# Later experts and paced row transfers in a convolution and mixture-of-experts kernel

## The chip, the cores and the metric

The kernel runs on one core of one Trainium2 chip. The metric is the device time of one execution in microseconds (us); lower is better.

## The reference

For an input `x` of shape (4, 56, 56, 128), in float32:

```python
x = x + conv(layernorm(x))        # involution: a 7x7 kernel made per pixel from x itself, 16 groups
t = x.reshape(4, 56 * 56, 128)
t = t + experts(layernorm(t))     # 8 experts, top 2 of a softmax gate, exact gelu, hidden size 256
out = t.reshape(4, 56, 56, 128)
```

`conv` reduces 128 channels to 32, normalizes, applies a relu and makes 16 x 49 kernel values for each pixel, which weigh the 7x7 patch around it. `experts` sends each token through its two chosen experts, `gelu(t @ W1 + b1) @ W2 + b2`, and adds the two results, each times its gate probability.

## The kernel before

The image is cut into seven bands of 8 rows (`NC`), over all four images: 1792 tokens, held as 16 columns of 112 partitions. All engines walk one common list of **beats**, 64 for a band; a stretch n is the beats 64n to 64n + 63, and "beat 38 of stretch 3" is offset o = 38 in it. Each engine has its own program, written out by beat, and runs it in order; only semaphores hold the engines together. So a beat is a place in a program, not a time: SyncE (SP), which issues most DMAs, and GpSimd (POOL) run ahead until a wait stops them.

In stretch n, TensorE makes the kernel values (`kernels`, L1151, two calls in every odd beat, counted by `kg_done`), ScalarE moves them to SBUF (`take_kernels`, L665), TensorE applies them to the patches (`apply`, L1185), VectorE masks the result (`take_conv`) and TensorE turns it back (`turn_back`); VectorE adds it to the band's rows `t_row` (`add_back`). Beside it the next rows are normalized (`rstd1` on POOL, L548), reduced (`turn_xn`, `reduce_channels`, the last in beat 41) and stored to a padded DRAM image (`put_xn`, L366, 28 DMAs, beats 8 and 45); windows of that image are loaded back (`load_window`, L383). At the end of the stretch the band is normalized again (`moments2` in beats 52 and 56, `rstd2` on POOL in beats 53 and 57, `apply2`) and its gate is computed (`turn_tn`, `gate`, `logits`). `turn_tn(n, 2)` in beat 62 waits in `misc_free` until VectorE has taken `logits(2n)`, which stands in VectorE's program at beat 62.

A band's way through the experts lies in the next two stretches:

- Beats 1 to 10 of stretch n + 1: softmax, top two and the row of each token in an expert-sorted list (`positions`).
- POOL scatters the 32 groups of rows to DRAM (`scatter`, L570): ten in beat 10, 22 in beat 24 after a wait for the convolution.
- SP loads the sorted rows (`load_rows`, L416) in nine groups of up to four tiles; the first two at `START - 2` once all 32 scatters have landed, group g + 2 at visit 4g + 1.
- From beat `START` = 40 on, 36 **visits** go over 35 tiles of 128 rows, 9 visits in 16 beats (`VISITS`), so that they end in beat 38 of stretch n + 2. In a visit TensorE turns a pair of tiles (`turn_pair`, L1246, each second visit; pair p at visit 2p - 2, the first pair of a band at visit 35 of the band before), and does one `first_product` (L1255) and one `second_product` (L1265); ScalarE does the gelu; VectorE does `put_y` (L988) and `stage` (L979). SP stores four tiles at a time (`store_rows`, L424, group k - 1 at visit 4k + 1).
- POOL gathers the results (`gather`, L584) in beats 43 to 61 of stretch n + 2 into eight slots `got`; VectorE adds them (`mix`, L1000) three beats later (`MIX_LAG`). A gather waits until the slot's last row is mixed.
- `store_out` (L405, 8 DMAs) waits for the band's 32 mixes, at beat 2 of stretch n + 3; `load_t` (L397, 8 DMAs, beat 3) waits until that store has landed, since bands n and n + 3 share a `t_row`.

After beat 448 there is no convolution left: bands 5 and 6 finish their experts, and band 6 its gathers, alone.

SP's program within one beat has this order: windows and `put_xn` first, then the first rows of a band, then what belongs to a visit, then `store_out` and `load_t`:

```python
                    if o == 8 and 2 * n + 3 < UNITS:
                        put_xn(2 * n + 3)
...
                if visit(beat):
                    m, i = visit(beat)
                    if i % 4 == 1 and i // 4 + 2 < GROUPS:
                        load_rows(m, i // 4 + 2)
```

Of the kernel before, what the change touches and what calls it, by code (L numbers as in the profile page):

```python
# [14 lines left out]
def metaformer_kernel(nc, x, w_reduce, gamma, beta, mean, var, w_span, b_span,  # L15
# [11 lines left out]
    NC = H // 8  # L27
    PW = W // 8
    STRIPS = 4
# [3 lines left out]
    COLS = STRIPS * B  # L33
    QUADS = 4
    STEPS = STRIPS * QUADS
# [12 lines left out]
    ROW = HID + HID + 2 + C  # L48
    SLOTS = NT + 1
    BEATS = 16 * QUADS  # L50
    START = 40
    VISITS = (0, 1, 2, 4, 6, 8, 10, 12, 14)
    PAIRS = (NT + 1) // 2

    SCATTER = {10: range(0, 10), 24: range(10, 2 * COLS)}
    GATHER = (43, 62)

    def part(m, count, total):

# [2 lines left out]
    def visit(beat):  # L62

        n, o = divmod(beat - BEATS - START, BEATS)
        if not 0 <= n < NC or beat % 16 not in VISITS:
            return None
        return n, sum(1 for b in range(o) if (START + b) % 16 in VISITS)

# [8 lines left out]
    def rows_moved(o, span):  # L77

        lo, hi = span
        if not lo <= o < hi:  # L80
            return range(0)
        return range(part(o - lo, hi - lo, 2 * COLS), part(o - lo + 1, hi - lo, 2 * COLS))
# [6 lines left out]
    with ctx:  # L89
# [143 lines left out]
        kg_done = sem("kg_done")  # L233
        kb_act = sem("kb_act")
        main_done = sem("main_done")
# [107 lines left out]
        def _(sp):  # L343
# [128 lines left out]
            for u in range(3):  # L472
                put_xn(u, (1,))

            for beat in range(BEATS * (NC + 2) + 3):
                n, o = divmod(beat, BEATS)
                if n < NC:
                    if o == 0:
                        load_window(n, 1, 0)
                    if o == 8 and 2 * n + 3 < UNITS:  # L480
                        put_xn(2 * n + 3)
                    if o in (18, 20, 22):
                        load_window(n, 1, (o - 16) // 2)
                    if o == 21 and 2 * n + 4 < UNITS:
                        load_x(2 * n + 4)
                    if o == 24 and n + 1 < NC:
                        load_window(n + 1, 0, 0)
                    if n == 0 and o in (26, 30, 34, 38):
                        load_experts((o - 26) // 4)
                    if n == 0 and o == 27:  # L490
                        zero_rows()
                    if o == 45 and 2 * n + 4 < UNITS:
                        put_xn(2 * n + 4)
                    if o == 39 and 2 * n + 5 < UNITS:
                        load_x(2 * n + 5)
                    if o in (50, 52, 54) and n + 1 < NC:
                        load_window(n + 1, 0, (o - 48) // 2)
                if o == START - 2 and 0 <= n - 1 < NC:
                    load_rows(n - 1, 0)
                    load_rows(n - 1, 1)  # L500
# [4 lines that stand above are left out]
                    if i % 4 == 1 and i > 4:  # L505
                        store_rows(m, i // 4 - 1)
                    if i == SLOTS - 1:
                        store_rows(m, GROUPS - 1)
                if o == 2 and 0 <= n - 3 < NC:
                    store_out(n - 3)  # L510
                if o == 3 and 0 < n < NC:
                    load_t(n)
            for i in range(3):
                sp.wait_ge(out_stored[i], 16 * 8 * len(range(i, NC, 3)))
# [2 lines left out]
        def _(pool):  # L517
# [35 lines left out]
            def rstd2(v):  # L553
                pool.wait_ge(ve2_ready, v + 1)
                if v:
                    pool.wait_ge(tn_ready, 2 * v)
                else:
                    pool.wait_ge(xn_ready, 4)
                nc.gpsimd.tensor_tensor(rs2[:, :], ve2[:, :], minus_half[0:T, :], ALU.pow).then_inc(pow2_done, 1)
                pool.wait_ge(pow2_done, v + 1)  # L560
                nc.gpsimd.tensor_tensor(nb2[:, :], nm2[:, :], rs2[:, :], ALU.mult).then_inc(rstd2_ready, 1)
                pool.wait_ge(rstd2_ready, v + 1)

            def scatter(n, i):
                if i == 0:
# [5 lines left out]
                                        tn[:, c * C:(c + 1) * C], None) \  # L571
                    .then_inc(scattered, 16)

            def gather(n, i):
                c, k = divmod(i, 2)
                if i == 0:
                    total = GROUPS * (n + 1)
                    pool.wait_ge(y_stored[0], 16 * ((total + 1) // 2))
                    pool.wait_ge(y_stored[1], 16 * (total // 2))
                slot = i % 8  # L580
                use = 2 * COLS * n + i
                if use >= 8:
                    pool.wait_ge(mixed, use - 8 + 1)
                pool.indirect_dma_start(got[:, slot * C:(slot + 1) * C], None, yrows[n % 2],  # L584
                                        bass.IndirectOffsetOnAxis(ap=pos[n % 2][:, k * COLS + c:k * COLS + c + 1], axis=0)) \
                    .then_inc(got_row[slot], 16)
# [4 lines left out]
            pool.wait_ge(bn_pow, 1)  # L591
            for u in range(1, 4):
                rstd1(u)
            for beat in range(BEATS * (NC + 2)):
                n, o = divmod(beat, BEATS)
                if 0 <= n - 1 < NC:
                    if o == 24 and n < NC:
                        pool.wait_ge(main_done, STEPS * n + 2 * STRIPS)
                    for i in SCATTER.get(o, ()):
                        scatter(n - 1, i)  # L600
                if 0 <= n - 2 < NC:
                    for i in rows_moved(o, GATHER):
                        gather(n - 2, i)
                if n < NC:
                    if o == 33 and 2 * n + 4 < UNITS:
                        rstd1(2 * n + 4)
                    if o == 48 and 2 * n + 5 < UNITS:
                        rstd1(2 * n + 5)
                    if o == 53:
                        rstd2(2 * n)  # L610
                    if o == 57:
                        rstd2(2 * n + 1)


        @block.scalar
        def _(act):
# [127 lines left out]
            for beat in range(BEATS * (NC + 2)):  # L744
# [3 lines left out]
                if live and Q + 1 < QUADS * NC and j % 2:  # L748
                    take_kernels(Q + 1, j // 2)
                if beat == BEATS + START - 1:  # L750
                    take_pair(0, 0)
# [28 lines left out]
        def _(dve):  # L780
# [275 lines left out]
            for beat in range(BEATS * (NC + 3)):  # L1056
                n, o = divmod(beat, BEATS)
                Q, j = divmod(beat, 16)
                live = n < NC
                if beat == BEATS + START - 2:  # L1060
                    dve.wait_ge(expert_loaded, 16 * 6)
                    for i in range(4):
                        stage(0, i)
                if j == 0 and visit(beat):
                    expert_visit(*visit(beat))
                if live and j in ((12, 14) if o < 16 else (4, 8)):
                    add_back(Q, int(j in (8, 14)))
                if live and j in (0, 2, 4, 6):
                    take_conv(4 * Q + j // 2)
                if j and visit(beat):  # L1070
                    expert_visit(*visit(beat))
                if live:
                    for k in range(4):
                        if o == REDUCE[k] + 2 and 2 * n + 2 + k // 2 < UNITS:
                            feat_lo(2 * (2 * n + 2) + k)
                    if o in (26, 27) and 2 * n + 4 < UNITS:
                        moments1(2 * n + 4, (o - 26,))
                    if o in (45, 46) and 2 * n + 5 < UNITS:
                        moments1(2 * n + 5, (o - 45,))
                    if o in (52, 53):  # L1080
                        moments2(2 * n, (o - 52,))
                    if o in (56, 57):
                        moments2(2 * n + 1, (o - 56,))
                    if o == 62:
                        logits(2 * n)
                if 0 <= n - 1 < NC:
                    if o == 1:
                        logits(2 * n - 1)
                        soft_max(n - 1)
                    if o == 3:  # L1090
                        top_two(n - 1)
                        top_first(n - 1)
                    if o == 4:
                        top_second(n - 1)
                    if o == 5:
                        second_chosen(n - 1)
                        ranks(n - 1)
                    if o == 8:
                        places(n - 1)
                    if o == 9:  # L1100
                        positions(n - 1)
                    if o == 10:
                        experts_of_tiles(n - 1)
                m, at = divmod(beat - MIX_LAG, BEATS)
                if 0 <= m - 2 < NC:
                    for i in rows_moved(at, GATHER):
                        mix(m - 2, i)


        @block.tensor  # L1110
# [256 lines left out]
```

## Time and profile before

| what | value |
|---|---|
| three runs | 1164.34, 1166.27, 1181.52 us; median 1166.27 |
| the profiled execution | 1177.09 us, span 1175.3 us |
| TensorE busy, share of span | 902.5 us, 77% |
| VectorE, ScalarE, POOL busy | 496.6, 554.9, 493.5 us |
| mean granted TensorE clock | 0.838 |
| stretches 1 to 6 | 122.5, 135.0, 143.4, 142.5, 129.4, 128.8 us |
| from the end of stretch 6 | 197.1 us |

The trace is of one execution; its times count from the first instruction. A stretch is told from the trace by ScalarE's moves of kernel values (L665), one for each odd beat, eight ahead of the first beat. A granted clock of 1.00 is 2.4 GHz, 0.50 is 1.2 GHz. SP's and POOL's rows of DMAs show when these were issued; when one landed is seen by who waits for it.

### The profile page before, as it was taken

Reading aid. Unit: us, or ns where it says so; the run is one execution under the profiler, and the core shown is the slowest. Engines: PE = TensorE matmul, PEld = TensorE weight load, DVE = VectorE, ACT = ScalarE, POOL = GpSimd, SP = SyncE. Lnnn points to the kernel's source line nnn. Section 1 sums busy time; section 2 is a strip of 40 time slices with the busy share of each in tenths; the row PEclk is TensorE's granted clock in tenths of the full one; section 3 lists DMA queues with packets and bytes.
Section 4 is the critical chain, followed back from the end, with each engine's and each line's share of the span. In section 5 each row is a group of like instructions: output and inputs, shape, how many; then the busy total and the mean of one; then the engine's idle time right before and its main releaser. Section 6 shows DMA issues by size and latency. Waiting matters only on the chain. (4 is left out here: it accounts for less than half of the span.)

```text
span 1175.3 us, 29676 instructions
## 1 busy us (share of the span) xinstructions
PE 902.5 (77%) x11249; PEld 806.9 (69%) x11249; DVE 496.6 (42%) x1612; ACT 554.9 (47%) x1198; POOL 493.5 (42%) x536
## 2 busy tenths in 40 slices
PE   2578679889998979988699886998799785725720
PEld 1467568778887968877688776887689775714610
DVE  6112134225454545426364364544554264504422
ACT  4444443356665557555465555654655244402410
POOL 3000011541056551566325572375615562657145
PEclk9987666779999778989699898998899786857865
DMA  6647862725474463836538365554545223323312
GB/s 147 148 89 162 261 146 41 172 66 136 109 183 127 116 157 92 211 93 138 136 86 208 95 157 127 145 137 121 143 107 143 81 69 83 86 69 90 104 52 67
DMA packets 184077, 144.02 MB, mean 123 GB/s; under 512 B 65110, under 2 KB 169558, under 8 KB 183488
## 3 DMA queue, kind: packets, MB, share of 16 engines
q1 hardware_dynamic: 168114, 115.03, 39.7%
q0 software_dynamic: 14336, 25.72, 8.4%
q8 instruction: 90, 1.47, 0.6%
q10 hardware_dynamic: 1486, 1.38, 0.5%
q14 instruction: 51, 0.42, 0.1%
HBM read 89.70 MB, written 52.36 MB: 121 GB/s over the span
## 5 line engine op out<-in xcount | busy, mean ns | idle before, releaser
L570 POOL DMA_INDIRECT xrows<-tn,pos x224 | 218.9, 977 | 325.6 <-DVE pos L958 151.0
L1151 PE MATMUL kg<-rT,wk 98*112 98x112 f32 x1792 | 272.7, 316 | 33.2 <-ACT kb L665 27.6
L665 ACT ACTIVATE kb<-kg 112x896 f32<-112x896 f32 x224 | 205.4, 917 | 187.5 <-PE kg L1151 186.3
L584 POOL DMA_INDIRECT got<-yrows,pos x224 | 214.5, 957 | 163.2 <-issue 70.8
L1151 PEld LDWEIGHTS kg<-rT,wk 98*112 98x112 f32 x1792 | 236.9, 209 | 59.4 <-ACT kb L665 40.9
L715 ACT ACTIVATE hT<-hy,staged 128x128 f32<-128x128 f32 x490 | 152.6, 365 | 195.1 <-PE hy L1255 192.4
L1185 PE MATMUL e<-kb,win 112*32 112x64 f32 x6272 | 199.8, 291 | 13.0 <-ACT kb L665 7.1
L979 DVE COPY staged<-table 128x642 f32 x245 | 125.2, 511 | 189.9 <-DVE yo L988 175.1
L1185 PEld LDWEIGHTS e<-kb,win 112*32 112x32 f32 x6272 | 169.3, 129 | 34.3 <-issue 17.9
L1255 PE MATMUL hy<-xT,staged 128*128 128x128 f32 x980 | 178.0, 310 | 13.4 <-DVE yo L988 11.9
L1265 PE MATMUL hy<-staged,hT 128*128 128x128 f32 x980 | 168.4, 299 | 4.1 <-ACT xT L707 1.9
L1255 PEld LDWEIGHTS hy<-xT,staged 128*128 128x128 f32 x980 | 149.4, 217 | 28.3 <-DVE yo L988 16.9
L1265 PEld LDWEIGHTS hy<-staged,hT 128*128 128x128 f32 x980 | 145.1, 212 | 7.5 <-ACT hT L715 3.3
L988 DVE TENSOR_TENSOR yo<-hy,staged 128x128 f32<-128x128 f32 x245 | 70.2, 287 | 143.1 <-PE hy L1265 142.6
L828 DVE TENSOR_TENSOR conv<-e,group_mask 128x448 f32<-128x448 f32 x112 | 69.6, 622 | 139.1 <-PE e L1185 138.8
L1246 PE MATMUL hy<-ident,xin 128*128 128x128 f32 x245 | 58.8, 324 | 70.5 <-DMA xin<-xrows 53.5
L1000 DVE SCALAR_TENSOR_TENSOR t_row<-got,wt,t_row 112x128 f32<-112x128 f32 x224 | 75.5, 349 | 78.3 <-DMA got<-yrows,pos 73.8
L1246 PEld LDWEIGHTS hy<-ident,xin 128*128 128x128 f32 x245 | 30.2, 159 | 82.9 <-DMA xin<-xrows 54.8
L548 POOL TENSOR_TENSOR rs<-ve,minus_half 112x8 f32<-112x8 f32 x14 | 23.6, 1689 | 150.4 <-DVE ve L799 150.3
L1197 PE MATMUL back<-ident,conv 128*112 128x128 f32 x448 | 76.0, 296 | 13.6 <-DVE conv L828 13.6
L707 ACT ACTIVATE xT<-hy 128x256 f32<-128x256 f32 x126 | 47.9, 380 | 49.4 <-PE hy L1246 49.4
L1197 PEld LDWEIGHTS back<-ident,conv 128*112 128x112 f32 x448 | 52.5, 146 | 18.2 <-DVE conv L828 15.2
(113 smaller groups left out, 611.0 us busy)
## 6 DMA issues: line engine op xcount, KB each, us to landing
win<-xpad SPq DMA_DIRECT2D x56, 784.0 KB
xin<-xrows SPq DMA_DIRECT2D x56, 256.0 KB
yrows<-yo SPq DMA_DIRECT2D x56, 256.0 KB
t_row<-in_x_dram SPq DMA_DIRECT2D x64, 112.0 KB
xpad<-xs SPq DMA_DIRECT2D x240, 28.0 KB
out_dram<-t_row SPq DMA_DIRECT2D x56, 112.0 KB
xs<-in_x_dram SPq DMA_DIRECT2D x48, 112.0 KB
xrows<-tn SPq DMA_DIRECT2D x4, 896.0 KB, 13.7
```

What stands on the lines that cost most here:

```text
L570: pool.indirect_dma_start(xrows[n % 2], bass.IndirectOffsetOnAxis(ap=pos[n % 2][:, i:i + 1], axis=0), tn[:, c * C:(c + 1) * C], None) \
L584: pool.indirect_dma_start(got[:, slot * C:(slot + 1) * C], None, yrows[n % 2], bass.IndirectOffsetOnAxis(ap=pos[n % 2][:, k * COLS + c:k * ...
L665: act.activation(kb[:, lo:lo + 8 * PATCHES].rearrange("p (h k) -> p h k", h=2), kg[0:WIN, :].rearrange("p (h k) -> p h k", h=2)[:, :, 0:4 ...
L715: ins = act.activation(hT_at(n, i)[:, f * 128:(f + 1) * 128], h_at(i)[:, f * 128:(f + 1) * 128], ACT.Gelu, bias=staged_at(n, i)[:, 2 * HID ...
L979: dve.tensor_copy(staged_at(n, i)[:, :], table[:, bass.ds(at, ROW)]).then_inc(weights_in, 1)
L1000: dve.scalar_tensor_tensor(out=to, in0=got[:, (i % 8) * C:(i % 8 + 1) * C], scalar=wt[n % 2][:, k * COLS + c:k * COLS + c + 1], in1=to, op ...
L1151: mm = pe.matmul(kg_bank[j % 2][0:WIN, i * PATCHES:(i + 1) * PATCHES], wk[:, at:at + WIN], r[:, :, :, b4 + i], start=True, stop=True, skip ...
L1185: mm = pe.matmul(to, w[:, at:at + 32], rhs, start=True, stop=True, skip_group_check=True)
L1197: mm = pe.matmul(back[0:T, s * 128:(s + 1) * 128], conv[t % 2][:, x_ * T:(x_ + 1) * T], ident[:, :], is_transpose=True, start=(x_ == 0), s ...
L1246: mm = pe.transpose(turned_at(i)[:, h * 128:(h + 1) * 128], xin[k % 2][:, at:at + C], ident[:, :])
L1255: mm = pe.matmul(h_at(i)[:, f * 128:(f + 1) * 128], staged_at(n, i)[:, f * 128:(f + 1) * 128], xT_at(i // 2)[:, at:at + 128], start=True, ...
L1265: mm = pe.matmul(y_at(i), hT_at(n, i)[:, f * 128:(f + 1) * 128], staged_at(n, i)[:, HID + f * C:HID + (f + 1) * C], start=(f == 0), stop=( ...
```

## The change

`START` goes from 40 to 44, so that all visits come 4 beats later. The 32 scatters are spread evenly over beats 10 to 41, the gathers over beats 47 to 65, the last ones in the next stretch. A new wait, `keep_pace`, holds POOL in each odd beat with such transfers until TensorE has done the kernel values of this beat. `rstd2` stands ahead of the gathers of its beat. `store_out` and `load_t` go from beats 2 and 3 to 5 and 6, and the additions that need the first `t_row` from beats 12 and 14 to 14 and 15. `put_xn` stays in beats 8 and 45.

```diff
-    START = 40
+    START = 44
...
-    SCATTER = {10: range(0, 10), 24: range(10, 2 * COLS)}
-    GATHER = (43, 62)
+    SCATTER = (10, 42)
+    GATHER = (47, 66)
...
-                if o == 2 and 0 <= n - 3 < NC:
+                if o == 5 and 0 <= n - 3 < NC:
                     store_out(n - 3)
-                if o == 3 and 0 < n < NC:
+                if o == 6 and 0 < n < NC:
                     load_t(n)
...
+            def keep_pace(beat):
+
+                Q, j = divmod(beat, 16)
+                if j % 2 and Q + 1 < QUADS * NC:
+                    pool.wait_ge(kg_done, 16 * (Q + 1) + j + 1)
+
...
                 if 0 <= n - 1 < NC:
-                    if o == 24 and n < NC:
-                        pool.wait_ge(main_done, STEPS * n + 2 * STRIPS)
-                    for i in SCATTER.get(o, ()):
+                    if len(rows_moved(o, SCATTER)):
+                        keep_pace(beat)
+                    for i in rows_moved(o, SCATTER):
                         scatter(n - 1, i)
-                if 0 <= n - 2 < NC:
-                    for i in rows_moved(o, GATHER):
-                        gather(n - 2, i)
+                if n < NC and o == 53:
+                    rstd2(2 * n)
+                if n < NC and o == 57:
+                    rstd2(2 * n + 1)
+                for late in range(2):
+                    moved = rows_moved(o + BEATS * late, GATHER)
+                    if 0 <= n - 2 - late < NC and len(moved):
+                        keep_pace(beat)
+                        for i in moved:
+                            gather(n - 2 - late, i)
...
-                if live and j in ((12, 14) if o < 16 else (4, 8)):
-                    add_back(Q, int(j in (8, 14)))
+                if live and j in ((14, 15) if o < 16 else (4, 8)):
+                    add_back(Q, int(j in (8, 15)))
...
-                if 0 <= m - 2 < NC:
-                    for i in rows_moved(at, GATHER):
-                        mix(m - 2, i)
+                for late in range(2):
+                    if 0 <= m - 2 - late < NC:
+                        for i in rows_moved(at + BEATS * late, GATHER):
+                            mix(m - 2 - late, i)
```

## Rows read from the trace of the kernel before

**Rows 1.** The page's part 1: busy us, share of the span, instructions.
```profile
PE 902.5 (77%) x11249; PEld 806.9 (69%) x11249; DVE 496.6 (42%) x1612; ACT 554.9 (47%) x1198; POOL 493.5 (42%) x536
```

**Rows 2.** Stretches: stretch 3, and all after stretch 6.
```profile
core 0: us, PE busy (x) PEld busy (x) DVE busy (x) ACT busy (x) POOL busy (x), PEclk, DMA share, GB/s
...
434.10:577.50 143.40, 123.08 (x1609) 111.57 (x1608) 68.92 (x223) 78.54 (x172) 70.34 (x72) 0.87 0.55 134
...
978.20:1175.30 197.10, 91.97 (x542) 81.71 (x542) 70.98 (x216) 46.96 (x147) 94.97 (x98) 0.68 0.29 79
```

**Rows 3.** The waits: us in total, times, longest us.
```profile
PE hy L1246 <- DMA xin<-xrows: 53.5, 7, 23.2
...
PE misc L1210 <- issue: 36.2, 5, 8.6
```

**Rows 4.** Timeline: last scatter to first rows, stretch 3; then stretches 1 and 6.
```profile
511.45 0.94 POOL L570 DMA_INDIRECT xrows<-tn,pos  x1 [0.30 <-issue]
...
512.32 0.71 PE L1265 MATMUL hy<-staged,hT 128*128 128x128 f32 x4
...
514.44 0.91 SPq L416 DMA_DIRECT2D xin<-xrows  x2
...
517.64 0.69 PE L1246 MATMUL hy<-ident,xin 128*128 128x128 f32 x2 [4.60 <-DMA xin<-xrows]
...
252.54 0.69 PE L1246 MATMUL hy<-ident,xin 128*128 128x128 f32 x2 [5.69 <-DMA xin<-xrows]
...
927.86 0.69 PE L1246 MATMUL hy<-ident,xin 128*128 128x128 f32 x2 [6.85 <-DMA xin<-xrows]
```

**Rows 5.** Groups by line: the reduction that stands in beat 41.
```profile
L1136 PE MATMUL misc<-xnT,wred 128*96 128x448 f32 x52 | 33.6, 738 | 2.8 <-ACT xnT L640 2.8
```

**Rows 6.** Stretches at the lower clock after six waits for `xin`; columns of rows 2.
```profile
517.20:527.40 10.20, 9.76 (x45) 8.89 (x45) 0.49 (x2) 6.14 (x12) 5.79 (x7) 0.50 0.48 126
...
923.40:947.30 23.90, 19.44 (x144) 19.08 (x144) 4.84 (x13) 8.91 (x19) 10.10 (x12) 0.50 0.31 82
sum 81.80, PE 73.99 PEld 69.82 DVE 14.47 ACT 45.41 POOL 34.44; mean PE 12.33 PEld 11.64 DVE 2.41 ACT 7.57 POOL 5.74
```

**Rows 7.** Timeline, end of stretch 3: gathers, a mix, then TensorE in beat 62.
```profile
535.36 1.00 POOL L584 DMA_INDIRECT got<-yrows,pos  x1 [5.68 <-DVE t_row L1000]
...
565.28 1.02 POOL L584 DMA_INDIRECT got<-yrows,pos  x1 [0.51 <-POOL nb L561]
...
572.07 0.35 DVE L1000 SCALAR_TENSOR_TENSOR t_row<-got,wt,t_row 112x128 f32<-112x128 f32 x1 [2.35 <-DMA got<-yrows,pos]
...
574.22 0.98 PE L1210 MATMUL misc<-ident,tn 112*128 112x112 f32 x4 [8.42 <-issue]
```

**Rows 8.** Stretches at the lower clock around beat 62 of stretches 2 to 6.
```profile
sum 81.90, PE 60.79 PEld 57.88 DVE 27.70 ACT 32.17 POOL 19.84; mean PE 12.16 PEld 11.58 DVE 5.54 ACT 6.43 POOL 3.97
```

**Rows 9.** Timeline of SP's queue in the first beats of stretch 4.
```profile
581.16 4.01 SPq L405 DMA_DIRECT2D out_dram<-t_row  x8
587.19 3.81 SPq L397 DMA_DIRECT2D t_row<-in_x_dram  x8
...
603.91 13.20 SPq L366 DMA_DIRECT2D xpad<-xs  x28
617.15 0.38 SPq L416 DMA_DIRECT2D xin<-xrows  x1
```

**Rows 10.** Timeline, stretch 4: VectorE ends beat 4's softmax; TensorE's visit in beat 18.
```profile
598.71 0.29 DVE L902 TENSOR_TENSOR sc<-eq,ramp 112x128 f32<-112x128 f32 x1
...
619.05 0.44 PE L1246 MATMUL hy<-ident,xin 128*128 128x128 f32 x2
...
620.14 1.02 PE L1151 MATMUL kg<-rT,wk 98*112 98x112 f32 x8
```

**Rows 11.** Timeline, stretch 2: SP behind `put_xn`, and TensorE's visit in beat 18.
```profile
333.40 0.38 SPq L416 DMA_DIRECT2D xin<-xrows  x1
...
335.60 0.44 PE L1246 MATMUL hy<-ident,xin 128*128 128x128 f32 x2
```

More of the change, by code:

```diff
@@ L473, in _ @@
                 put_xn(u, (1,))
-            for beat in range(BEATS * (NC + 2) + 3):
+            for beat in range(BEATS * (NC + 2) + 6):
                 n, o = divmod(beat, BEATS)
@@ L593, in _ @@
                 rstd1(u)
-            for beat in range(BEATS * (NC + 2)):
+            for beat in range(BEATS * (NC + 3)):
                 n, o = divmod(beat, BEATS)
                 if 0 <= n - 1 < NC:
-                    if o == 24 and n < NC:
-                        pool.wait_ge(main_done, STEPS * n + 2 * STRIPS)
-                    for i in SCATTER.get(o, ()):
+                    if len(rows_moved(o, SCATTER)):
+                        keep_pace(beat)
+                    for i in rows_moved(o, SCATTER):
                         scatter(n - 1, i)
-                if 0 <= n - 2 < NC:
-                    for i in rows_moved(o, GATHER):
-                        gather(n - 2, i)
+                if n < NC and o == 53:
[8 more added lines that the diff above has]
+                            gather(n - 2 - late, i)
                 if n < NC:
@@ L608, in _ @@
                         rstd1(2 * n + 5)
[L609 to L612, printed above, removed]
         @block.scalar
```

## The prediction

> **What bounds the kernel now.** I read the page's busy shares first, then busy time by stretch, then the waits, then the timeline around the two longest ones. TensorE is the busiest engine with 902.5 us, 77% of the span [rows 1]. Stretch 3 is one of the long ones: 143.4 us of which TensorE is busy 123.1, so 20 us are idle, and the granted clock is 0.87 [rows 2]. The waits name two places [rows 3]. The first is the wait for `xin`, 53.5 us in seven times, 23.2 of it after the last convolution. The second is `turn_tn` behind an unnamed releaser ("issue"), 36.2 us in five times.
>
> The first wait in detail [rows 4]: POOL issues the last scatter of a band at 511.45, SP the load of the sorted rows at 514.44, and TensorE starts `turn_pair` at 517.64: 6.2 us from one to the other. TensorE had ended the last visit at 513.0, so it stands 4.6 us. It costs more than that: from 517.2 on the granted clock is 0.50, the lower level (1.2 GHz), for 10.2 us [rows 6]. Six such stretches, one behind each wait of this kind in stretches 1 to 6, sum to 81.8 us with TensorE busy for 74.0; at the upper level that work would take half, so each wait costs another 74.0 / 2 / 6 = 6.2 us.
>
> The second wait is in beat 62 [rows 7]. `turn_tn(n, 2)` needs `logits(2n)`, which stands in VectorE's program behind 27 mixes; the 27th gather was issued at 565.28 and mixed at 572.07, and TensorE, idle for 8.42 us, went on at 574.22. POOL worked without a pause from 535.36 to 565.28 on 18 gathers and three reciprocal roots. So TensorE waits for POOL's rate there. Five lower-clock stretches around this place hold 60.8 us of TensorE work [rows 8], which is 30.4 us lost to the clock.
>
> **The change part by part.**
>
> *Scatters.* The last one now stands in beat 41 and waits for that beat's kernel values, the visit that needs the rows in beat 42. So the wait doesn't go, it changes its cause from POOL's rate to the pace. After beat 41's kernel values TensorE has `reduce_channels`, two matmuls of 0.74 [rows 5], and one second product of 0.7 [rows 4], 2.2 us; the rows still need 6.2. It stands 4.0 us instead of 4.6, in four stretches: -2.4. In stretch 1 there are no visits yet and the turn stands behind beat 43, so 1.5 and one more pair of kernels (1.0, rows 10): 3.7 against 5.69, -2.0. In stretch 6 there is no reduction: 5.5 against 6.85, -1.3. Together about -6 us, and the lower clock behind each wait stays. The bounds: nothing gained, and -30 if all six waits (53.5 less 23.2) went [rows 3].
>
> *Visits 4 beats later.* 2.25 visits of 1.1 us each (619.05 to 620.14 [rows 10]) move from beside the convolution to behind it, where TensorE is busy 92 of 197 us [rows 2] and band 6's experts wait 23.2 us for their own scatters anyway [rows 3]: -2.5 us. If they are not hidden there, 0.
>
> *Gathers.* Ahead of `logits` in beat 62 there are now 21 mixes (gathers of beats 47 to 58, 32 over 19 beats), not 27. But eight of the 27 gathers were issued long before, and 18 after the first mix in beat 46 had freed a slot, before the 27th. Now all start in beat 47: 20 before the 21st, with the same three roots, two of them moved ahead of their beat's gathers. A gather takes POOL 0.94 + 0.30 = 1.24 us [rows 4], so the roots cost 29.9 - 18 x 1.24 = 7.6, and the 21st is issued 20 x 1.24 + 7.6 = 32.4 us after the first, against 29.9 from the restart [rows 7]. The new start in beat 47 comes a little before that restart, which followed VectorE's beat 46. I take the two as equal: 0 us. Bounds: +2.5 in each of five stretches, +12; and -36.2 [rows 3] - 30.4 [rows 8] = -67 if the wait vanished.
>
> *`rstd2` first, pace waits.* Behind `keep_pace` on POOL are only transfers and roots of the same beats; POOL is behind the beats from 48 on by the sum above, so the pace seldom holds it: 0. If it did, it is in the +12.
>
> *`store_out` and `load_t` 3 beats later, visits' loads 4 beats later.* Here SP's queue has to be followed, and I find the largest term. Before, `load_rows` of group 6 (visit 17) stood in beat 6, ahead of `put_xn` in beat 8. Now visit 17 stands in beat 10, behind it. `put_xn` issues 28 DMAs, 13.2 us of SP's time [rows 9]. Moreover `store_out` now waits for the last mix in beat 4. In stretch 4's times VectorE ends its work of beat 4 at 599.0 [rows 10], a mix of 0.35 [rows 7] makes 599.4. Store and load hold SP for 587.19 + 3.81 - 581.16 = 9.8 us [rows 9], to 609.2, where `put_xn` had started at 603.91. It ends at 622.4, the load of group 6 is issued there, and 3.2 us later (514.44 to 517.64 [rows 4]) the rows are in: 625.7. TensorE needs them in visit 22, beat 18, which it reached at 619.05 [rows 10]. A new wait of 6.7 us. SP's store of expert results of visit 17 is behind the same queue and holds VectorE's `put_y` in visit 21 until about the same time, so it is no second term. This happens in stretches 3, 4 and 5: there both `store_out` and `put_xn` exist. With the clock behind it each costs 6.7 + 6.2 = 12.9, three 38.7 us. In stretch 2 there is no store ahead; group 6 is issued where `put_xn` ended, 333.40, lands at 336.6, and TensorE came at 335.60 [rows 11]: 1.0 us. `put_xn` in beat 45 now stands ahead of group 2 (visit 1, beat 46), but that is needed only in beat 54: nine beats of 143.4 / 64 = 2.2 us [rows 2] make 20 us, against 13.2 + 3.2 = 16.4: 0, at worst 2 us in each of three stretches.
>
> The Trainium skill, "DMA: Bandwidth & Descriptors", section "Issuing engines are not separate DMA queues", calls the sequencer's time to initiate a DMA usually small relative to the DMA itself. By that rule it would hardly matter behind which transfers a load is issued. The row speaks against it here: 13.20 us for 28 issues on SP [rows 9].
>
> *After the last beat.* Up to six mixes of 0.35 us now stand among the softmax steps of band 6: +2 us.
>
> **Sum.** -6 - 2.5 + 38.7 + 1.0 + 2 = +33 us. On the profiled execution, 1177.1 us around a span of 1175.3, this is 1210. That execution lies 10.8 us above the median of the three runs, 1166.3; against the median the forecast is 1199 us, 2.8% slower.
>
> **Rivals.**
>
> 1. *SP's order costs nothing.* If the issue of 28 DMAs shrinks where SP doesn't wait for data, or beats 5 to 17 take TensorE 7 us longer than in the trace, group 6 arrives in time. For it: only 6.7 us have to be found. Against it: `put_xn` took 13.2 us with its data ready. Then -6 - 2.5 + 2 = -6.5, 1160 us.
> 2. *The wait in beat 62 goes.* Mechanism: `logits` needs six mixes fewer, and POOL starts with free slots in beat 47. If the 21st row is mixed before TensorE reaches beat 62, all five waits and the lower clock behind them go: 33 - 67 = -34, 1132 us, faster by 2.9%. It decides where POOL's 32.4 us become shorter than TensorE's way from beat 47 to 62. Against it: POOL has no pause in [rows 7], and all its work of this stretch still stands there.
> 3. *Both get worse.* Pacing makes each gather start later beside window loads; VectorE then waits longer and the second root too: +12; and the lower clock behind the new waits lasts as long as the longest here, 23.9 us instead of 13.6 on average [rows 6], +5 for each of three. Then about 1226 us.
> 4. *The pace does nothing* (POOL is already behind) is no case of its own: the places on SP remain.
>
> **How the numbers follow.** The forecast, a new wait in beat 18 in three stretches, gets 0.50 and 1185 to 1213; rival 1 gets 0.22; rival 2 0.10; rival 3 0.18. A measurement tells about 2% from no change: 1143 and 1190. Rival 2 is faster: 0.10. Rival 1 and the low end of the forecast (0.08) are within 2%: 0.30. The rest is slower: 0.60. The range leaves out rival 2 and the top of rival 3: 1153 to 1226.
>
> **What would show it.** In the changed profile the SP queue shows 28 `xpad` issues, then the `xin` issue, and behind it a wait of TensorE's L1246 for `xin` of 6 to 8 us in beat 18 of stretches 3 to 5, some 1 us in stretch 2, none in 6; the sum of waits for `xin` rises from 53.5 to about 70 us, in ten or eleven times. The wait in beat 42 stays at 4 to 6 us, the one in beat 62 at 5 to 11. I am wrong if the new wait is missing, or if `turn_tn`'s 36.2 us fall below 15.

## The result and the profile after

The changed kernel takes 1205.52 us (median of ten runs, 1200.2 to 1214.12), the kernel before in the same comparison 1167.89 us: a ratio of 1.0329, 95% interval 1.0289 to 1.037. It is slower by 37.6 us, as forecast (1199, 1153 to 1226).

Busy time, part 1 of the page of the changed kernel; its span is 1204.4 us:

```profile
PE 901.1 (75%) x11249; PEld 808.6 (67%) x11249; DVE 497.3 (41%) x1612; ACT 556.3 (46%) x1198; POOL 494.1 (41%) x536
```

No engine's busy time is more than 1.4 us above that in [rows 1]. Span less TensorE's busy time ("not busy" below) is 1204.4 - 901.1 = 303.3 us against 1175.3 - 902.5 = 272.8: the 29 us between the two profiled executions are all time in which TensorE stands. That pair hides a part, though: the profiled execution before lies 9 us above its median, and the three profiles of that kernel (two are in experiments 9 and 10) have 272 to 274 us not busy with busy times from 878 to 903. At the median its busy time would then be about 893 us (an estimate: 1167.9, less 1.8 us around the span, less 273), 8 less than the 901.1 after. So some 30 of the 37.6 us are standing and some 8, by this estimate, work at the lower clock. The waits after (us in total, times, longest us):

```profile
PE hy L1255 <- DMA xin<-xrows: 51.5, 7, 20.7
PE misc L1219 <- issue: 42.3, 5, 10.1
...
PE hy L1255 <- issue: 21.8, 5, 7.3
...
PE misc L1237 <- DVE cum L929: 7.4, 7, 4.2
```

The first two are those of [rows 3], at 53.5 and 36.2 us before. The third is new: `turn_pair` for rows whose load came late. It stands 1.36, 6.17, 7.34 and 6.71 us in beat 18 of stretches 2 to 5, and nothing in stretch 6. The last is TensorE's wait for the ranks of the softmax (`cum`): 7.4 us against 3.9 before, and 7.0 to 8.8 in every run of the changed plan against 3.9 to 4.9 in every run of the old one. That this comes from the mixes that now stand among the softmax steps is argued, not shown. Stretch 4, where the prediction followed SP's queue [rows 9], first SP, then TensorE, then VectorE (start us, us, engine, line, form, count, and in brackets the idle time before it and what ended it):

```profile
603.35 4.02 SPq L404 DMA_DIRECT2D out_dram<-t_row  x8
609.38 4.65 SPq L396 DMA_DIRECT2D t_row<-in_x_dram  x8
614.08 13.43 SPq L365 DMA_DIRECT2D xpad<-xs  x28
627.55 0.39 SPq L415 DMA_DIRECT2D xin<-xrows  x1
627.98 0.51 SPq L423 DMA_DIRECT2D yrows<-yo  x1
...
621.76 1.76 PE L1194 MATMUL e<-kb,win 112*32 112x64 f32 x56
630.86 0.66 PE L1255 MATMUL hy<-ident,xin 128*128 128x128 f32 x2 [7.34 <-issue]
...
631.60 0.29 DVE L996 TENSOR_TENSOR yo<-hy,staged 128x128 f32<-128x128 f32 x1 [9.76 <-DMA yrows<-yo]
```

SP issues 8 + 8 + 28 transfers in one row and only then the load of group 6, at 627.55; TensorE, done at 623.5, goes on at 630.86, 3.3 us after the issue. VectorE, held by the store behind it, goes on 0.7 us later, so its wait lies beside TensorE's.

The stretches (columns of [rows 2]): the fourth, the time from the last move of kernel values on, and the three stretches at the lower clock behind the long waits of beat 18:

```profile
585.60:733.30 147.70, 123.25 (x1609) 112.98 (x1608) 69.02 (x222) 78.67 (x171) 70.56 (x73) 0.85 0.52 130
...
971.10:1204.40 233.30, 117.59 (x902) 104.72 (x901) 95.00 (x300) 62.56 (x194) 127.30 (x132) 0.71 0.29 80
479.00:489.20 10.20, 8.38 (x88) 7.88 (x89) 3.06 (x7) 2.45 (x6) 1.98 (x2) 0.50 0.93 243
625.70:639.40 13.70, 8.54 (x88) 8.05 (x89) 3.18 (x8) 2.44 (x6) 1.96 (x2) 0.50 0.80 202
775.90:786.10 10.20, 8.29 (x87) 7.80 (x88) 3.06 (x7) 2.45 (x6) 1.95 (x2) 0.50 0.93 249
```

Stretch 4 grew from 142.5 to 147.7 us. The end took 230.8 us before (from 944.5) and 233.3 after. The granted clock does fall to 0.50, the lower level, within each long wait of beat 18 and stays there for some 8 us after it: 25.2 us of TensorE's work, half of which, 12.6, is what the lower level costs by itself.

### The profile page after: what moved, and what is told of

Same layout as the page of the kernel before. It is cut to its first block and busy times, and to the rows that moved or that the text cites. A ratio compares the mean times of both kernels' runs of the same rounds, so it can differ in the third digit from the quotient of the medians.

```text
span 1204.4 us, 29702 instructions
## 1 busy us (share of the span) xinstructions
PE 901.1 (75%) x11249; PEld 808.6 (67%) x11249; DVE 497.3 (41%) x1612; ACT 556.3 (46%) x1198; POOL 494.1 (41%) x536
## 5 line engine op out<-in xcount | busy, mean ns | idle before, releaser
L1160 PE MATMUL kg<-rT,wk 98*112 98x112 f32 x1792 | 272.5, 317 | 31.4 <-ACT kb L673 28.0
L589 POOL DMA_INDIRECT got<-yrows,pos x224 | 213.7, 954 | 174.2 <-PE kg L1160 69.5
L1264 PE MATMUL hy<-xT,staged 128*128 128x128 f32 x980 | 182.5, 316 | 10.1 <-DVE yo L996 9.1
L1274 PE MATMUL hy<-staged,hT 128*128 128x128 f32 x980 | 171.3, 303 | 2.3 <-ACT xT L715 1.6
L1264 PEld LDWEIGHTS hy<-xT,staged 128*128 128x128 f32 x980 | 152.9, 223 | 21.4 <-DVE yo L996 14.4
L1274 PEld LDWEIGHTS hy<-staged,hT 128*128 128x128 f32 x980 | 149.7, 218 | 5.5 <-ACT hT L723 2.6
L1255 PEld LDWEIGHTS hy<-ident,xin 128*128 128x128 f32 x245 | 29.9, 161 | 102.6 <-DMA xin<-xrows 52.8
L1206 PE MATMUL back<-ident,conv 128*112 128x128 f32 x448 | 73.3, 288 | 19.2 <-DVE conv L836 18.9
```

The costliest lines, as they stand in the source:

```text
L1160: mm = pe.matmul(kg_bank[j % 2][0:WIN, i * PATCHES:(i + 1) * PATCHES], wk[:, at:at + WIN], r[:, :, :, b4 + i], start=True, stop=True, skip ...
L1206: mm = pe.matmul(back[0:T, s * 128:(s + 1) * 128], conv[t % 2][:, x_ * T:(x_ + 1) * T], ident[:, :], is_transpose=True, start=(x_ == 0), s ...
L1255: mm = pe.transpose(turned_at(i)[:, h * 128:(h + 1) * 128], xin[k % 2][:, at:at + C], ident[:, :])
L1264: mm = pe.matmul(h_at(i)[:, f * 128:(f + 1) * 128], staged_at(n, i)[:, f * 128:(f + 1) * 128], xT_at(i // 2)[:, at:at + 128], start=True, ...
L1274: mm = pe.matmul(y_at(i), hT_at(n, i)[:, f * 128:(f + 1) * 128], staged_at(n, i)[:, HID + f * C:HID + (f + 1) * C], start=(f == 0), stop=( ...
```

## The experiments

My theory after the result: SP's program now puts `put_xn` ahead of the load of group 6, and the wait this makes in beat 18, with the lower clock behind it, is the loss. Rivals: SP's lateness is only handed on from place to place; the pace that now holds POOL is the cost; the chain to beat 62 grew. Edits are against the changed kernel where nothing else is said.

**1. `put_xn` behind the load.**

```diff
-                    if o == 8 and 2 * n + 3 < UNITS:
+                    if o == 11 and 2 * n + 3 < UNITS:
```

> The changed kernel with put_xn(2n+3) moved from beat 8 to beat 11, so that SP passes the load and the store of visit 17 (beat 10) first. Theory (SP's order): the waits of TensorE in beat 18 of stretches 2 to 5 (1.3, 6.1, 7.3, 6.7 us, 21.4 together) go, and with them the lower clock behind three of them, 6.2 us each by the estimate of the prediction: 21.4 + 18.6 = 40 us less, about 1166 us, ratio to the kernel before 0.99 to 1.01. Rival 1 (the new pace of POOL makes the kernel slower, SP's order does not): no change, 1205 us, ratio 1.03. Rival 2 (the later put_xn only hands its 13 us to the window loads of beats 18 to 24): the wait in beat 18 goes, TensorE waits for windows in beats 32 to 40 instead, 1185 to 1205 us.

Measured: 1198.76 us, ratio 1.0236 (1.0212 to 1.026). The waits of beat 18 are gone, but only 7 us of time with them, and not busy is still 1196.8 - 893.2 = 303.6 us. SP, VectorE and TensorE in stretch 4 of this run:

```profile
609.44 14.81 SPq L365 DMA_DIRECT2D xpad<-xs  x28
...
627.19 2.98 SPq L352 DMA_DIRECT2D xs<-in_x_dram  x4
...
642.23 1.65 DVE L792 BATCH_NORM_STATS2 st<-xs 112x6 f32<-112x128 f32 x8 [6.60 <-DMA xs<-in_x_dram]
...
645.05 1.22 PE L1264 MATMUL hy<-xT,staged 128*128 128x128 f32 x4 [6.53 <-DVE yo L996]
```

The input rows of the next unit, a load of beat 21, stand behind `put_xn`; VectorE waits for them 6.60 us, its `put_y` stands behind that, and TensorE waits 6.53 us in beat 30. From the start of that load's issue to VectorE's start it is 15 us (627.19 to 642.23), so SP's order is only a part of this lateness; what else held the rows is not shown. Over the whole run TensorE's waits for `yo` in its first products rise from 9.1 to 19.8 us: about half of what beat 18 lost is found again there, and the rest is spread over rows that differ by as much from profile to profile. So the wait is handed on, as the second rival said, though not to the windows it named.

**2. SP's order alone, in the kernel before.**

```diff
-                    if o == 8 and 2 * n + 3 < UNITS:
+                    if o == 5 and 2 * n + 3 < UNITS:
```

> The kernel before with one line changed: put_xn(2n+3) in beat 5 in place of 8, so that it stands ahead of the load and store of visit 17 (beat 6), as in the changed kernel; nothing else of the change. Theory (SP's order): put_xn still starts when the rows are normalized, after beat 7, and ends 13.3 us later; group 6 lands 3.2 us after that, 16.8 us after beat 7; its visit 22 stands first in beat 16, which TensorE reached 9 us after beat 7: a new wait of about 7.7 us in each of stretches 2 to 5, with 6.2 us of lower clock each 4 x 13.9 = 56 us more, ratio 1.04 to 1.05. Rival 1 (the slowdown needs the pace or the later gathers): no change, ratio 1.00.

Measured: 1208.53 us, ratio 1.0336 (1.0309 to 1.0363). The waits of this run:

```profile
PE hy L1246 <- DMA xin<-xrows: 55.0, 7, 23.2
PE misc L1210 <- issue: 40.2, 6, 8.5
PE hy L1246 <- issue: 32.5, 4, 8.4
```

One line of SP's program, moved ahead of visit 17 in the old plan, makes the same new row (7.88, 8.41, 7.82 and 8.38 us, at visit 22, which is beat 16 in this plan) and a slowdown of the same size, though with 32.5 us of new waits against 21.8. So SP's order is enough to cause such a loss; how much of the changed kernel's loss it is, experiments 5, 6 and 12 tell. The waits came as expected; the time rose by 38 us against 1170.7, not by 56, so each microsecond waited cost 1.2, not 1.7. Not busy is 1202.9 - 893.9 = 309.0 us, 36 above the kernel before, which leaves little of the 38 for the clock. The Trainium skill, "DMA: Bandwidth & Descriptors", section "Issuing engines are not separate DMA queues", calls a sequencer's time to initiate a DMA usually small relative to the DMA. For a single transfer the rows agree (the load of group 6 takes SP 0.39 us, and 3.3 us from issue to TensorE); it is 28 issues in one row ahead of a load that cost 3% here, and the 13.20 us of [rows 9] do not speak against that sentence of the page, as the prediction had it.

**3 and 4. No pace for the scatters; no pace for the gathers.**

```diff
-                    if len(rows_moved(o, SCATTER)):
-                        keep_pace(beat)
```

> The changed kernel without keep_pace ahead of the scatters (the gathers keep theirs). Theory (the wait in beat 42 is now made by the pace): POOL ends the 32 scatters 32 x 1.25 = 40 us after beat 10, several beats ahead of beat 42, so the rows are loaded in time; the six waits for xin in beat 42 (4.5, 4.7, 5.9, 4.7, 4.8, 6.3, together 30.8 us) go with 6.2 us of lower clock each: up to 68 us less, about 1140 us, ratio 0.97 to 0.98; the wait in beat 18 stays at 6 to 7 us. Rival (SP reaches the load too late, or the scatters land late beside the window loads of beats 18 to 24): the wait in beat 42 keeps at least 3 us, 1190 to 1205 us.

```diff
                     if 0 <= n - 2 - late < NC and len(moved):
-                        keep_pace(beat)
```

> The changed kernel without keep_pace ahead of the gathers (the scatters keep theirs). Theory (POOL's rate from beat 47 on makes the wait in beat 62): eight gathers go out ahead of beat 50, so POOL has 12 instead of 20 to issue from there to the 21st, some 10 us less; the waits of turn_tn in beat 62 (42.3 us in five) shrink to under 15 us, with their lower clock up to 60 us less: 1145 to 1170 us. Rival (the rows land late beside the three window loads of beats 50 to 54, whoever issues the gathers when): the waits in beat 62 stay above 30 us, 1190 to 1205 us.

Measured: 1168.47 us without the scatters' pace (1160.6 to 1181.21; the kernel before 1170.7), 1206.47 without the gathers', ratio 1.0301 (1.0268 to 1.0333). Waits of the first:

```profile
PE misc L1217 <- issue: 44.8, 5, 10.0
...
PE hy L1253 <- DMA xin<-xrows: 25.9, 5, 21.1
...
PE hy L1253 <- issue: 20.3, 5, 6.5
```

Freeing the scatters takes the waits of beat 42 from 30.8 us in six to about 1.2 each in four, and 37 us off the time, not the 65 expected. The gathers' pace costs nothing, which missed my expectation. The reason is seen in the changed kernel's trace around beat 62 of stretch 4 (VectorE, POOL, VectorE, TensorE):

```profile
717.28 0.17 DVE L807 TENSOR_TENSOR ve<-vi,sq 112x8 f32<-112x8 f32 x1
...
717.52 1.82 POOL L558 TENSOR_TENSOR rs<-ve,minus_half 112x8 f32<-112x8 f32 x1 [2.02 <-DVE ve L807]
719.43 0.35 POOL L560 TENSOR_TENSOR nb<-nm,rs 112x8 f32<-112x8 f32 x1
720.15 1.02 POOL L589 DMA_INDIRECT got<-yrows,pos  x1 [0.38 <-POOL nb L560]
...
726.47 1.33 DVE L1008 SCALAR_TENSOR_TENSOR t_row<-got,wt,t_row 112x128 f32<-112x128 f32 x4 [4.28 <-DMA got<-yrows,pos]
...
729.51 0.22 DVE L862 TENSOR_TENSOR lg<-misc,gate_bias 112x64 f32<-112x64 f32 x1
...
729.95 0.98 PE L1219 MATMUL misc<-ident,tn 112*128 112x112 f32 x4 [7.92 <-issue]
```

POOL stands 2.02 us for VectorE's moments, so it is not POOL's rate from beat 47 on that is last here. Its second root comes at 717.52, four gathers that `logits` needs stand behind the root (the first at 720.15), VectorE mixes them at 726.47 and reaches `logits` at 729.51. From the moments to TensorE it is 12.5 us. Without the gathers' pace the chain is the same, here in the trace of experiment 4 (VectorE, POOL, TensorE): 12.4 us from the moments on.

```profile
711.62 0.17 DVE L806 TENSOR_TENSOR ve<-vi,sq 112x8 f32<-112x8 f32 x1
711.87 1.72 POOL L558 TENSOR_TENSOR rs<-ve,minus_half 112x8 f32<-112x8 f32 x1 [1.02 <-DVE ve L806]
...
724.23 0.98 PE L1218 MATMUL misc<-ident,tn 112*128 112x112 f32 x4 [10.13 <-issue]
```

(The kernel before has the same chain with one gather behind the root, the row at 565.28 in [rows 7].)

**5 and 6. SP relieved; SP relieved and the scatters free.** The store goes out strip by strip, three strips of `load_t` follow three beats earlier than now, and `put_xn` is cut in two halves; the changes inside `store_out` and `load_t` are left out here:

```diff
-                    if o == 8 and 2 * n + 3 < UNITS:
-                        put_xn(2 * n + 3)
+                    if o in (8, 11) and 2 * n + 3 < UNITS:
+                        put_xn(2 * n + 3, (o // 11,))
...
+                if o in (56, 60) and 0 <= n - 2 < NC:
+                    store_out(n - 2, [(o - 56) // 4])
+                if o == 1 and 0 <= n - 3 < NC:
+                    store_out(n - 3, [2])
+                if o == 3 and 0 < n < NC:
+                    load_t(n, [0, 1, 2] if n >= 3 else range(STRIPS))
...
-                    store_out(n - 3)
-                if o == 6 and 0 < n < NC:
-                    load_t(n)
+                    store_out(n - 3, [3])
+                if o == 6 and 3 <= n < NC:
+                    load_t(n, [3])
```

> The changed kernel with SP's queue relieved around the first beats: store_out goes out strip by strip as its mixes are done (two strips in beats 56 and 60 of the stretch before, the third in beat 1, the last in beat 5), load_t follows for three strips in beat 3 and for the last in beat 6, and put_xn(2n+3) is cut in two halves of 14 DMAs, in beats 8 and 11. All transfers are still made. Theory (SP's lateness in beats 6 to 30 costs time, the rows of group 6 first): the waits for xin in beat 18 (21.4 us in four) fall below 4 us in sum without new waits of more than 2 us in beats 26 to 36, and the lower clock behind them goes (3 x 5 us): 1160 to 1172 us, ratio 1.00; the waits in beat 42 (30.8 us) and beat 62 (42 us) stay. Rival (the lateness is only handed on, or the pace of POOL's transfers is the cost): 1190 us or more.

> As e5_strips, and the 32 scatters no longer wait for the pace (the gathers still do). Theory (SP's lateness and the pace of the scatters are two costs that add): what e3_scatter_free gained over the changed kernel, 37 us, comes on top of what e5_strips gains: 1120 to 1140 us, ratio 0.96 to 0.975, with waits in beat 18 under 4 us in sum and those in beat 42 at about 1.3 us each. Rival (TensorE makes up in one place what it waits in another, so the two gains overlap): 1155 us or more.

Measured: 1186.55 us, ratio 1.0195 (1.0138 to 1.0253); with free scatters 1144.75 us, 0.9808 (0.9757 to 0.9859). Waits of the first:

```profile
PE hy L1261 <- DMA xin<-xrows: 51.3, 7, 20.7
PE misc L1225 <- issue: 44.2, 5, 11.5
...
PE hy L1261 <- issue: 2.0, 2, 1.1
```

The waits of beat 18 are gone, and those of beat 30 stay under 2 us. Yet the gain is 19 us where my theory had 34 to 46, and 15 us slower than the upper end expected: SP's lateness, all three relieved places together, is worth about 20 us, and something else about 18. With free scatters the time is 5 us above the range expected, and 24 us under experiment 3: again SP's part.

**7 and 8. The chain to beat 62 cut**, in the kernel of 6 and in the changed kernel alone:

```diff
-    GATHER = (47, 66)
+    GATHER = (47, 65)
-    MIX_LAG = 3
+    MIX_LAG = 4
...
-                    if o == 62:
+                    if o == 61:
                         logits(2 * n)
```

> As e6_strips_free, and the chain VectorE's moments, POOL's second root, gathers, mixes, logits, TensorE in beat 62 is cut: gathers over beats 47 to 64, mixes four beats behind them and not three, and logits(2n) in VectorE's program at beat 61, so that only rows gathered ahead of the second root stand ahead of it. Theory (the wait in beat 62 is for mixes whose gathers stand behind the second root): its five waits (42 us) fall below 15 us in sum, and with half of the lower clock around them the time is 1075 to 1105 us, ratio 0.92 to 0.945. Rival (POOL's rate holds the mixes in any case, so TensorE waits at another place of beats 58 to 70): within 10 us of e6_strips_free.

> The changed kernel with only the chain to beat 62 cut (gathers over beats 47 to 64, mixes four beats behind them, logits(2n) at beat 61); the pace, SP's order and store_out as changed. Theory (the three costs, SP's order, the pace of the scatters and the chain to beat 62, add): what e7_logits_early gained over e6_strips_free, 34 us, comes off the changed kernel too: 1165 to 1178 us, ratio 1.00 to 1.01; waits in beat 62 under 15 us in sum for 42, those in beats 18 (21 us) and 42 (31 us) as they were. Rival (TensorE, no longer held in beat 62, reaches beat 18 earlier and waits the more there for SP's queue): beat 18 waits of 9 us and more in stretches 3 to 5, 1190 us or more.

Measured: 1110.75 us for the three cuts together (1109.18 to 1115.47), ratio 0.9542 (0.9489 to 0.9595); 1170.91 us for this one alone, 1.0016 (0.9985 to 1.0048). Of the first, busy time and three waits, then of the second three waits:

```profile
PE 881.4 (80%) x11249; PEld 787.1 (71%) x11249; DVE 495.6 (45%) x1612; ACT 552.9 (50%) x1198; POOL 495.6 (45%) x536
```

```profile
PE hy L1259 <- DMA xin<-xrows: 25.6, 5, 20.6
...
PE misc L1223 <- ACT tn L692: 11.8, 10, 4.4
...
PE misc L1223 <- issue: 3.4, 1, 3.4
```

```profile
PE hy L1255 <- DMA xin<-xrows: 51.6, 7, 20.6
...
PE hy L1255 <- issue: 21.8, 5, 6.9
PE misc L1219 <- ACT tn L688: 21.5, 12, 5.0
```

The chain's 42.3 us of waits (3.4 are left in the first, none in the second) give way to shorter ones for ScalarE's `tn`; with these the second keeps some 18 us in beat 62, a little over the 15 I had expected. TensorE does not lose the gain again in beat 18: 21.8 us there, as without the cut. With all three cuts, 226.0 us are left not busy (1107.4 - 881.4), and this version beats both kernels. The three cuts end 6 us above the range I gave them, the single one within its range.

**9 to 11. The kernel before twice more, and 5 once more**, unchanged, for their profiles.

> The kernel before once more, unchanged, for a second profile. Theory (its first profiled execution, 1177 us, lies 10 us above the median because the lower clock lasted longer in it, with the same waits): 1163 to 1170 us, six waits for xin and five in beat 62 of the same sizes within 1 us each, the time in the lower clock under 384 us. Rival (its waits differ from one execution to the next by more than that): a sum of waits for xin or in beat 62 that is off by more than 6 us.

> The kernel before, unchanged, for one more profile, since both so far (1177 and 1178 us) lie 10 us above its median. Theory (what varies from execution to execution is TensorE's busy time, by the clock, and not its idle time): at a time of about 1167 us, TensorE busy near 893 us and 273 us not busy, as in the other two profiles. Rival (the waits vary): TensorE busy near 902 us as before and only 263 us not busy.

> The kernel of e5_strips again, for a second profile (its first was at 1183 us, at the low end of its runs of 1183 to 1192). Theory (idle time constant, busy time varies): 277 us not busy within 3 us, whatever the time; the difference of medians to the kernel before, 20 us, then lies for 4 us in idle time and for the rest in the clock. Rival: more than 283 us not busy, that is, waits that the first profile did not show.

Measured: 1169.54 us (median of ten; 0.9994, interval 0.9948 to 1.0039, to the kernel before), and single executions of 1154.49 and 1193.09 us. Busy time in the second and third profile of the kernel before (executions of 1177.7 and 1154.49 us, spans 1175.7 and 1152.7):

```profile
PE 903.2 (77%) x11249; PEld 807.9 (69%) x11249; DVE 496.7 (42%) x1612; ACT 554.9 (47%) x1198; POOL 492.8 (42%) x536
```

```profile
PE 878.3 (76%) x11249; PEld 782.9 (68%) x11249; DVE 497.3 (43%) x1612; ACT 554.3 (48%) x1198; POOL 495.0 (43%) x536
```

Not busy is 272.8, 272.5 and 274.4 us in the three profiles of the kernel before, while TensorE's busy time goes from 878.3 to 903.2 for the same instructions. So its executions differ in busy time, not in waits taken together. Single waits did not repeat within the 1 us expected: one in beat 62 was 8.62 and 5.29 us, one for `xin` 4.41 and 1.81. For the kernel of 5 the second profile says otherwise; its page and first wait (span 1191.3):

```profile
PE 895.1 (75%) x11249; PEld 801.2 (67%) x11249; DVE 496.7 (42%) x1612; ACT 555.6 (47%) x1198; POOL 495.0 (42%) x536
```

```profile
PE misc L1225 <- issue: 56.8, 5, 12.2
```

296.2 us not busy, 19 more than in its first profile and against the 277 expected, 12.6 of it in beat 62: 56.8 us against 44.2, and against 33 to 36 in the three profiles of the kernel before. So the first profile of 5 had shown only a part. That TensorE comes earlier to beat 62, with SP relieved, and waits the longer there would explain it, but is argued.

**12. SP relieved and the chain cut, scatters paced**: the edits of 5 and 8 together.

> e5_strips and e8_logits_only together: SP relieved, the chain to beat 62 cut, the scatters still paced. Theory (in e5_strips the time gained in beat 18 was handed on to beat 62, whose waits rose to 44 and 57 us in its two profiles, so with beat 62 free the whole 21 us of waits in beat 18 and the clock behind them come off): 1130 to 1146 us, that is 25 to 40 us under e8_logits_only, with waits in beat 18 under 4 us and in beat 62 under 20 us in sum. Rival (the 19 us of e5_strips are all that SP's lateness costs, and costs only add): 1148 to 1156 us.

Measured: 1150.05 us (1140.4 to 1152.9), ratio 0.9829 (0.9744 to 0.9913). Its waits:

```profile
PE hy L1261 <- DMA xin<-xrows: 50.6, 7, 19.8
...
PE misc L1225 <- ACT tn L694: 13.2, 10, 4.3
```

The theory (that with beat 62 free the relief of SP is worth 25 to 40 us) missed: it is worth 21, as its rival said. The medians of all combinations run, as gains on the changed kernel's 1205.5:

```
SP relieved                    1186.6   -19
scatters free                  1168.5   -37
chain to beat 62 cut           1170.9   -35
SP, scatters                   1144.8   -61  (sum of the parts -56)
SP, chain                      1150.1   -55  (sum of the parts -54)
all three                      1110.8   -95  (sum of the parts -91)
```

The three costs add within 5 us, which is no more than the intervals of these runs (4 to 10 us either way). No run shows that one of them hides another.

## Why the prediction was right

The time is 6.5 us above the forecast and inside the forecast's own range, 1185 to 1213. Its mechanism is shown: [rows 9] and [rows 10] gave the place, and experiment 2 makes such a wait from nothing else. But the size came out right by luck in part, through errors that cancelled: the clock some 10 us too dear, against a gain in beat 42 that did not come (6 us) and standing in beat 62 and for the ranks that was put at nothing (6 and 3.5 us).

**`load_rows` behind `put_xn`, the wait: right.** Predicted 1.0 and three times 6.7, 21.1 us; measured 1.4, 6.2, 7.3 and 6.7, 21.6. That VectorE's wait behind the same queue is no second term fits the rows (9.76 us, beside TensorE's), and so does the 0 for group 2 behind the `put_xn` of beat 45.

**The clock behind it: too dear.** The sum had 3 x 6.2 = 18.6 us, the average price of [rows 6]. The three stretches show 12.6, and the whole step, taken away, gave back 19 (SP relieved), 24 (with the scatters free) and 21 (with the chain cut), not 39.7. By the estimate above the clock took some 8 us in all. Why it took less than the three stretches hold is not shown. One reason could be that a lower-clock stretch ahead of a wait that another engine ends costs nothing, because TensorE would only have waited longer. The profiles do not settle it: in the two of experiment 5 the one with 8.7 us more busy time has 19 us less not busy, but in the three of the kernel before 25 us more busy time came with the same time not busy, and the span grew by 23.

**The wait in beat 42: -6 us predicted, none gained.** It is 4.45, 4.70, 5.86, 4.66, 4.81 and 6.31 us, 30.8 in all against 30.3 before [rows 3]. The end of the scatters did move to the pace, as the prediction said; what failed is the 2.2 us of work that I set beside the way of the rows. TensorE and POOL there, stretch 4:

```profile
673.10 1.02 PE L1160 MATMUL kg<-rT,wk 98*112 98x112 f32 x8
673.94 0.93 PE L1145 MATMUL misc<-xnT,wred 128*96 128x448 f32 x2
674.71 0.61 PE L1274 MATMUL hy<-staged,hT 128*128 128x128 f32 x4
679.98 0.44 PE L1255 MATMUL hy<-ident,xin 128*128 128x128 f32 x2 [4.66 <-DMA xin<-xrows]
...
674.77 0.97 POOL L569 DMA_INDIRECT xrows<-tn,pos  x1 [0.30 <-issue]
```

From the end of the kernel values (674.12) to the end of the second product (675.32) there are 1.2 us: the matmuls overlap, and the 0.74 of [rows 5] is a mean over both clocks (537 to 1062 ns in that trace). The last scatter starts 0.65 us behind the kernel values, not at them, and its rows then need 5.2 us to TensorE's start (674.77 to 679.98), not 6.2.

**The wait in beat 62: 0 predicted, +6 in the trace, more behind it.** 42.3 us against 36.2, inside the bound of +12. The step that failed is "POOL's rate": it counted 32.4 against 29.9 us of POOL's work, but after the change POOL stands for the moments (2.02 us), and the chain from there is what ends last. Three profiles of the kernel before have 33 to 36 us here, the kernel of experiment 5 has 44 and 57. With SP relieved, the time is still 20 us above the kernel before, and not busy is higher by 4 and 23 us in the two profiles, so much of the other half of the loss probably lies here; two profiles that differ so much do not prove it. That the chain itself grew, by the four gathers behind the root instead of one, is argued from the two traces; no run put the old gathers alone into the new kernel, and cutting the chain (experiment 8) takes away more than the change had added.

**After the last beat: -2.5 + 2 predicted, +2.5 measured** (230.8 to 233.3), as much as the last wait in beat 62, which lies in it, grew (7.8 to 10.1). So about 0 for the rest, as summed.

**The pace.** Rival 4 was wrong: POOL does stand for it, 107.6 us ahead of scatters and 69.5 ahead of gathers. For the scatters it costs 37 us against letting them run, but the waits of beat 42 are as long as they were before, when POOL's rate set them. Rivals 1 and 2 are ruled out by the rows above; of rival 3 the sign in beat 62 came true, its longer lower clock not.

So of the 37.6 us some 20 are SP's lateness, by the runs that relieve it. The rest is argued: longer standing in beat 62 in the main, and a few microseconds for the ranks. Beat 42 gave nothing back, because the pace lets the last scatter go just one visit ahead of the turn of its rows.

## What to carry to other kernels

Move a consumer in one engine's program and you move its loads past everything else in the issuing queue: write down that queue beat by beat, with the time that its issues take, before you trust a delay of "four beats". Price a wait by its own length, and take the clock behind it as a bound: here the new waits cost 0.9 to 1.2 us for each microsecond waited, not the 1.9 of the sum. Busy time in one profile cannot settle that price, because it moved by 25 us between executions of one kernel. Where several waits repeat in each stretch, cut them one at a time and together: here their costs added within the noise, and the waits of the two largest (the scatters' end and the chain to beat 62) stood in the kernel before as well.

## What the runs showed that I had not expected

- The same kernel, with the same 273 us not busy, ran at 1154 and at 1177 us: TensorE's busy time alone moved by 25 us. A difference between two single profiles says little about totals, and the sum of waits in beat 62 moved by 12.6 us as well between two profiles of the kernel of experiment 5.
- The waits of three mechanisms on different queues (SP's issues, POOL's scatters, a VectorE to POOL chain) added within 5 us, inside the intervals, in the three combinations run; I had expected TensorE to meet in one place what it was spared in another.
- An order of issues alone, `put_xn` three beats earlier in the kernel before, costs 3%; 28 issues in one row take SP 12 to 15 us here.
